# Two graph-attention layers: 128-wide state products issued earlier, and in 4 of 16 steps the mask and maxima added by VectorE from SBUF and one bank, the relu done by GpSimd

## What was changed

- In steps 9, 11, 13 and 15 of each layer TensorE writes no score bank. It writes the negated row maxima once for each half into a bank of its own (the bank of the first half is read by no step). VectorE adds mask (SBUF, bf16), column constant and that bank into a tile, and in a second instruction adds the relu. GpSimd makes the relu of these steps.
- The other 12 steps share three score banks.
- The 16 state products come before f1 in the first layer; in the second layer 8 of them come between the two halves and 8 before the second f1.
- ScalarE copies the column constants first, then f1, then the rest.
- Idle-filling products: from 10 to 5 between the halves of the second layer; ahead of the maxima from (7, 5) in both to (2, 2) in the first and (4, 4) in the second.

```diff
+ROW_STEPS = (9, 11, 13, 15)
+BANK_STEPS = tuple(u for u in range(STEPS) if u not in ROW_STEPS)
-WARM_START, ..., WARM_NORM, WARM_HALF = 21, 13, 7, 8, 2, 3, 20, 10
-WARM_MAXIMA, WARM_ROWS = (7, 5), 4
+WARM_START, ..., WARM_NORM, WARM_HALF = 21, 13, 7, 8, 2, 3, 20, 5
+WARM_MAXIMA, WARM_ROWS = ((2, 2), (4, 4)), 4
...
+        gw_sum = k_rows[:, 2:4, :].bitcast(F32)
...
         def score_bank(u):
-            return (4, 7)[u % 2] if u < T else (4, 7, 5, 6)[u % 4]
+            n = BANK_STEPS.index(u)
+            return (4, 7)[n % 2] if u < T else (4, 7, 6)[n % 3]
+        def less_top_bank(k, half):
+            return (wh_banks[k][2], f2_bank[0])[half]
...
# GpSimd
+            def row_relus(k):
+                pool.wait_ge(S["f1_ready"], 2 * (k + 1))
+                pool.wait_ge(S["fcol_saved"], WH_BANKS * (k + 1))
+                for u in ROW_STEPS:
+                    if u >= YBUFS:
+                        pool.wait_ge(S["gprob_ready"], k * STEPS + u - YBUFS + 1)
+                    pool.tensor_scalar(gy[:, u % YBUFS, :], f1row[:, halves[u // T]], fcol[:, u % T, 1:2], 0.0, ALU.add, ALU.max
+                                       ).then_inc(S["rowrelu_ready"], 1)
+            row_relus(0)
             deviations(0, 1)
+            row_relus(1)
...
# VectorE
                 def exponent(u):
                     y = gy[:, u % YBUFS, :]
+                    if u in ROW_STEPS:
...
+                        v.tensor_tensor(y, gw_sum[:, ROW_STEPS.index(u) % 2, :], y, ALU.add).then_inc(S["arg_ready"], 1)
+                        return
...
+                def masked_row(u):
+                    half, t = u // T, u % T
+                    dve.wait_ge(S["lesstop_psum"], 2 * k + half + 1)
+                    if u in ROW_STEPS[2:]:
+                        dve.wait_ge(S["arg_ready"], k * STEPS + u - 3)
+                    v.scalar_tensor_tensor(out=gw_sum[:, ROW_STEPS.index(u) % 2, :], in0=noedge_t[:, t, halves[half]],
+                                           scalar=fcol[:, t, 2:3], in1=psum[:, less_top_bank(k, half), :],
+                                           op0=ALU.add, op1=ALU.add).then_inc(S["wsum_ready"], 1)
...
                 for u in range(STEPS):
+                    if u + 1 in ROW_STEPS:
+                        masked_row(u + 1)
                     exponent(u)
...
# ScalarE (states: the copy of Wh out of its banks; columns: the copy of the column constants)
-                columns(0)
+                if k == 0:
+                    turn_in(2, bank_a[0])
+                    for b in range(WH_BANKS):
+                        columns(b)
+                    for h in range(2):
+                        f1_row(h)
+                else:
+                    f1_row(0)
+                    columns(0)
+                    states(0)
+                    turn_in(3, bank_a[1], (1,))
+                    for b in range(1, WH_BANKS):
+                        columns(b)
+                    f1_row(1)
...
-                for b in range(1, WH_BANKS):
-                    columns(b)
-                for b in range(WH_BANKS):
+                for b in range(k, WH_BANKS):
                     states(b)
...
-                    if u + RELUS_AHEAD < STEPS:
+                    if u + RELUS_AHEAD in BANK_STEPS:
                         relu(u + RELUS_AHEAD)
...
# TensorE, k == 0
                     for h in range(2):
                         f2_of(h)
+                    states_of(range(T))
                     for h in range(2):
                         f1_of(h)
# TensorE, k == 1
                     turn_out(2 + k, a_banks, (0,))
                     f2_of(0)
                     f1_of(0)
+                    pe.wait_ge(S["gout_ready"], 2 * k)
+                    states_of(tiles_of(0))
                     keep_warm(WARM_HALF, f1_bank[1])
                     turn_out(2 + k, a_banks, (1,))
                     f2_of(1)
+                    states_of(tiles_of(1))
                     f1_of(1)
...
# TensorE, scores
                     less_rows(b, top_row[:, halves[half]]).then_inc(S["gscore_ready"], 1)
+                    if u in (1, T):
+                        if half:
+                            pe.wait_ge(S["rowmax_done"], 2 * (k + 1) * T)
+                        mm(psum[:, less_top_bank(k, half), :], minus_s[:], top_row[:, halves[half]], start=True, stop=True
+                           ).then_inc(S["lesstop_psum"], 1)
...
-                        gat_scores(issued)
+                        if issued in BANK_STEPS:
+                            gat_scores(issued)
```

More of the change, by code:

```diff
@@ L46 @@
 TOP_AT = 5
+ROW_STEPS = (9, 11, 13, 15)
+BANK_STEPS = tuple(u for u in range(STEPS) if u not in ROW_STEPS)
 FIRSTS = (TH, TH + 1)
 NORM_FIRST = 3
-WARM_START, WARM_FOLD, WARM_QKV, WARM_TOPS, WARM_AHEAD, WARM_SCORES, WARM_NORM, WARM_HALF = 21, 13, 7, 8, 2, 3, 20, 10
-WARM_MAXIMA, WARM_ROWS = (7, 5), 4
+WARM_START, WARM_FOLD, WARM_QKV, WARM_TOPS, WARM_AHEAD, WARM_SCORES, WARM_NORM, WARM_HALF = 21, 13, 7, 8, 2, 3, 20, 5
+WARM_MAXIMA, WARM_ROWS = ((2, 2), (4, 4)), 4
 WEXT = D + 3
@@ L195, in score_bank, with last_in_bank @@
         def score_bank(u):
-            return (4, 7)[u % 2] if u < T else (4, 7, 5, 6)[u % 4]
+            n = BANK_STEPS.index(u)
+            return (4, 7)[n % 2] if u < T else (4, 7, 6)[n % 3]
+        def last_in_bank(u):
+            return max((m for m in BANK_STEPS if m < u and score_bank(m) == score_bank(u)), default=None)
+        def less_top_bank(k, half):
+            return (wh_banks[k][2], f2_bank[0])[half]
         def sums(k, half):
@@ L221, in build @@
                  "wh_psum wh_ready f2_ready f1_psum f1_ready fcol_saved alone_ready alone_psum alone_saved "
-                 "small less_one top_ready top_psum toprow_ready gscore_ready relu_ready arg_ready gprob_ready "
+                 "small less_one top_ready top_psum toprow_ready lesstop_psum wsum_ready rowrelu_ready gscore_ready relu_ready arg_ready gprob_ready "
                  "gpv_step gout_ready elu_out result_ready mask_in divided ctx_in rcp_ready spread_ready last_divided wo_ready gfold_ready").split()
@@ L680, in exponent @@
                 def exponent(u):
-                    dve.wait_ge(S["gscore_ready"], k * STEPS + u + 1)
-                    dve.wait_ge(S["relu_ready"], k * STEPS + u + 1)
                     y = gy[:, u % YBUFS, :]
+                    if u in ROW_STEPS:
+                        dve.wait_ge(S["wsum_ready"], k * len(ROW_STEPS) + ROW_STEPS.index(u) + 1)
+                        dve.wait_ge(S["rowrelu_ready"], k * len(ROW_STEPS) + ROW_STEPS.index(u) + 1)
+                        v.tensor_tensor(y, gw_sum[:, ROW_STEPS.index(u) % 2, :], y, ALU.add).then_inc(S["arg_ready"], 1)
+                        return
+                    dve.wait_ge(S["gscore_ready"], k * len(BANK_STEPS) + BANK_STEPS.index(u) + 1)
+                    dve.wait_ge(S["relu_ready"], k * len(BANK_STEPS) + BANK_STEPS.index(u) + 1)
                     v.scalar_tensor_tensor(out=y, in0=psum[:, score_bank(u), :], scalar=fcol[:, u % T, 2:3], in1=y,
                                            op0=ALU.add, op1=ALU.add).then_inc(S["arg_ready"], 1)
+                def masked_row(u):
[6 more added lines that the diff above has]
+                                           op0=ALU.add, op1=ALU.add).then_inc(S["wsum_ready"], 1)
                 def epilogue_steps(half):
@@ L882, in _ @@
             for k in range(2):
-                turn_in(2 + k, bank_a[k], (0, 1) if k == 0 else (1,))
                 def projected(b):
@@ L899, in states, with f1_row @@
                     a.copy(wh[:, tiles, 0:D], o[:, :, 0:D]).then_inc(S["wh_ready"], 1)
-                for h in range(2):
+                def f1_row(h):
                     act.wait_ge(S["f1_psum"], 2 * k + h + 1)
@@ L1331, in f1_of, with states_of @@
                     less_rows(f1_bank[h], alone_row[:, halves[h]]).then_inc(S["f1_psum"], 1)
+                def states_of(ts):
+                    for t in ts:
+                        b = wh_banks[k][t // PER_BANK]
+                        last = mm(psum[:, b, t % PER_BANK * WEXT:(t % PER_BANK + 1) * WEXT], hT[:, t * P:(t + 1) * P],
+                                  gw_s[:, k, :], start=True, stop=True)
+                        if t % PER_BANK == PER_BANK - 1 or t == T - 1:
+                            last.then_inc(S["wh_psum"], 1)
                 if k == 0:
@@ L1362, in gat_scores @@
                     half, t = u // T, u % T
-                    if u >= T + 4:
-                        pe.wait_ge(S["arg_ready"], k * STEPS + u - 3)
-                    elif u >= T + 2:
+                    b, before = score_bank(u), last_in_bank(u)
+                    if before is not None:
+                        pe.wait_ge(S["arg_ready"], k * STEPS + before + 1)
+                    elif b in f2_bank:
                         pe.wait_ge(S["rowmax_done"], 2 * (k + 1) * T)
-                    elif u >= 2:
```

(8 more changed lines are left out.)

## The computation

```python
Wh = jnp.einsum('bni,io->bno', h, W)              # per layer, 1024 x 128 per graph
f1 = Wh @ a1                                      # one number per node (row i)
f2 = Wh @ a2                                      # one number per node (column j)
e = leaky_relu(f1[:, :, None] + f2[:, None, :], negative_slope=0.2)
scores = jnp.where(adj > 0, e, NEG_BIG)
attention = softmax(scores, axis=2)               # 1024 x 1024 per graph
h_prime = jnp.einsum('bij,bjo->bio', attention, Wh)
# layer 2: x + elu(h_prime * mask);  layer 3: x + relu(h_prime)
```

## The kernel as it stood

| | before |
|---|---|
| time of the profiled execution | 314.77 us |
| its span (slowest of 8 cores; the cores 311.2 to 313.3) | 313.3 us |
| granted TensorE clock, mean of the cores | 0.992 to 1.0 |
| busy: PE / DVE / ACT / POOL | 296.1 / 221.2 / 175.1 / 51.1 us |
| share of the chain that ended last: PE / DVE / ACT | 68% / 14% / 4% |

### One profiled run, no edit

One profiled execution on the slowest core, in us unless ns is written; L12 is line 12 of the kernel. 1 busy time (PEld: TensorE's weight loads), 2 busy tenths in 40 slices (PEclk: granted clock), 3 DMA queues, 4 the chain that ended last, 5 costly groups with the idle time before them and its releaser, 6 DMA issues.

```text
span 313.3 us, 4810 instructions; the slowest of 8 cores (311.2 to 313.3 us)
## 1 busy us (share of the span) xinstructions
PE 296.1 (95%) x1659; PEld 124.0 (40%) x1659; DVE 221.2 (71%) x629; ACT 175.1 (56%) x306; POOL 51.1 (16%) x43
## 2 busy tenths in 40 slices
PE   8889899998999999999999999999999999899994
PEld 3434344444442222222222222224644658355573
DVE  2873666427678788888888887650786967968662
ACT  1314514343556446788887886784137794266860
POOL 3702965932200100000000000000240001100000
PEclk9999999999999999999999999999999999999999
DMA  6998107042003200000000000100000000000010
GB/s 177 320 329 228 51 1 267 0 92 47 1 0 90 65 0 3 2 0 3 3 2 3 0 3 2 34 20 0 2 0 0 0 3 0 0 2 0 1 37 33
DMA packets 5862, 14.24 MB, mean 45 GB/s; under 512 B 1087, under 2 KB 2370, under 8 KB 5838
## 3 DMA queue, kind: packets, MB, share of 16 engines
q1 hardware_dynamic: 5838, 13.93, 15.2%
HBM read 10.73 MB, written 0.52 MB: 36 GB/s over the span
## 4 chain that ended last, share of the span: by engine, by line
PE 68%; DVE 14%; DMA 5%; issue 5%; ACT 4%; SPq 3%; POOL 1%; DVEq 0%
PE banks L1410 10%; PE banks L1176 8%; PE banks L1078 7%; PE banks L1003 6%; PE banks L1148 6%; DMA q_rows<-maxrow 3%; PE banks L1317 3%; PE banks L958 3%; DVE h_parts L562 3%; PE banks L1155 2%; PE banks L992 2%; PE banks L1370 2%; DVE xn L469 2%; PE banks L1013 2%; SPq L285 2%
## 5 line engine op out<-in xcount | busy, mean ns | idle before, releaser
L875 ACT ACTIVATE work<-banks,shrink 128x512 f32<-128x512 f32 x128 | 79.0, 687 | 28.5 <-PE banks L1155 28.1
L562 DVE CUSTOM_DVE_ANT_0 h_parts<-banks,noedge 128x512 bf16<-128x512 f32 x128 | 81.3, 688 | 13.8 <-PE banks L1078 12.2
L1078 PE MATMUL banks<-k_rows,q_rows 48*128 48x512 f16 x128 | 42.6, 384 | 1.9 <-DVE rowmax L562 1.7
L1155 PE MATMUL banks<-q_rows,k_rows 50*128 50x512 f16 x128 | 41.6, 384 | 0.0
L1176 PE MATMUL banks<-work,vp 128*32 128x512 f32 x256 | 38.3, 605 | 0.4 <-ACT work L875 0.4
L360 POOL TENSOR_TENSOR rstd<-var,minus_half 128x4 f32<-128x4 f32 x8 | 8.0, 1014 | 167.3 <-DVE var L463 167.3
L1410 PE MATMUL banks<-wh,work 128*128 128x129 f32 x256 | 35.0, 285 | 0.0
L385 POOL TENSOR_SCALAR noedge_t<-stage 128x1024 bf16<-128x1024 int32 x8 | 30.1, 3760 | 21.8 <-DMA stage<-in_adj_t 21.3
L1410 PEld LDWEIGHTS banks<-wh,work 128*128 128x128 f32 x256 | 30.4, 191 | 5.3 <-issue 3.6
L686 DVE SCALAR_TENSOR_TENSOR work<-banks,fcol,work 128x512 f32<-128x512 f32 x32 | 23.2, 747 | 10.7 <-PE banks L1317 10.6
L1148 PE MATMUL banks<-noedge_t,identb_s 64*64 64x512 bf16 x128 | 25.8, 400 | 0.5
(11 more groups left out here) (192 smaller groups left out, 399.8 us busy)
## 6 DMA issues: line engine op xcount, KB each, us to landing
stage<-in_adj SPq DMA_DIRECT2D x8, 512.0 KB, 11.5
stage<-in_adj_t SPq DMA_DIRECT2D x8, 512.0 KB, 6.9
crossed<-noedge_t SPq DMA_DIRECT2D x2, 512.0 KB, 5.7
late_s<-in_late_pack SPq DMA_DIRECT2D x1, 995.5 KB, 16.7
gru_s<-in_gru_pack SPq DMA_DIRECT2D x1, 643.0 KB, 7.4
q_rows<-qp SPq DMA_DIRECT2D x6, 96.0 KB, 3.2
k_rows<-kp SPq DMA_DIRECT2D x6, 96.0 KB, 3.2
xs<-in_x SPq DMA_DIRECT2D x1, 512.0 KB, 5.0
```

The lines of the kernel that those rows point to most:

```text
L562: v.tensor_tensor_reduce(junk[:, n % 2, 0:HALF], psum[:, bank, :], noedge[:, t, halves[h]], 1.0, LOWEST, ALU.add, ALU.max, rowmax[:, h, hp ...
L875: a.activation(work[:, n % PROBS, :], psum[:, score_at(n), :], ACT.Exp, scale=shrink[:]).then_inc(S["prob_ready"], 1)
L1078: return mm(psum[:, slot_bank(slot_at[use]), :], q_rows[rows, hp, t * P:(t + 1) * P], k_rows[rows, hp, halves[h]], start=True, stop=True)
L1155: mm(psum[:, score_at(n), :], k_rows[rows, hp, kt * P:(kt + 1) * P], q_rows[rows, hp, halves[half]], start=False, stop=True, skip_group_ch ...
```

## On the chip

New time over old: 0.9929, so faster.

The changed kernel takes 312.71 us (median of 4 runs, 311.92 to 313.46) against 315.49 us before (4 runs, 315.16 to 315.91). The ratio of the two is 0.9929, 95% interval 0.9904 to 0.9954: faster by 0.7%, between 1.5 and 3.0 us. The profiled execution took 311.92 us, its span 310.1 us.

The account below looks back on a forecast made before the run. TensorE was taken to set the pace in the attention steps, with VectorE's added passes limiting the gain. Layers 0.4 + 1.3, preludes + 0.8 - 0.5, sum 2.0 us less: 313.4 us, range 311.8 to 315.2 us.

Parts of the forecast that it names:

- first prelude: Ahead of the first attention layer: f1 2 us later and ScalarE's copies and relus become the limit, 0.5 us more.
- first layer's steps: First layer's attention steps: products end near 266.0 us against 266.48 before, a gain of 0.4 us.
- second prelude: Ahead of the second layer: constants earlier, 8 of 12 idle-filling products remain, half the state products replace filling; 0.8 us less.
- second layer's steps: Second layer's attention steps: VectorE's finish is shorter by two operations, so about 1.3 us of gain remain.
- four steps without scores free 2.3 us of TensorE a layer: Attention steps: four save about 2.6 us a layer, less 0.32 us for the second half's new bank of maxima.
- VectorE's extra passes cap the second layer at 1.3 us: Second layer: VectorE's four more passes, about 0.73 us each, leave about 1.3 us of TensorE's 2.3 us saving.
- about 0.4 us remain in the first layer: First layer's second half: VectorE's last addition ends near 264.3 us, exponential and products follow, leaving 0.4 us gain.
- The rival's 1.5 us for this prelude: First prelude: ScalarE's longer work costs 1.5 us; part of the way to about 316.2 us, chance of slower 0.12.
- GpSimd slowing VectorE's passes, the rival: Attention loops: GpSimd's relus beside VectorE in SBUF slow its passes, both loops gain nothing; about 316.2 us, slower 0.12.

## Afterwards

### Why the prediction held in its sum and missed in its parts

The prediction was 2.0 us less, 313.4 us, range 311.8 to 315.2 us; the kernel took 312.71 us, 2.8 us less by the medians and 2.2 us by the ratio, 0.9929 (0.9904 to 0.9954). Its parts, against the traces of a core at the full clock:

| part | forecast, us | measured, us |
|---|---|---|
| first prelude | +0.5 | -0.1 |
| first layer's steps | -0.4 | -0.1 |
| second prelude | -0.8 | -1.1 (-0.3 on two cores at a low clock) |
| second layer's steps | -1.3 | -1.95 |
| sum | -2.0 | -3.3 (-2.4 on these two cores) |

The sum came near partly by luck. A core at the full clock gained 3.3 us in the four stages, 1.3 us more than forecast, and of this the low clock on some cores, which the prediction did not have, took 0.85 us on each of them.

**The main cause.** The gain comes from the second layer: 1.95 us from its steps without scores, where TensorE set the end before and after, and 1.1 us from its prelude. The same steps in the first layer gave 0.1 us, since there VectorE, with four more passes and the normalisation behind them, took over the end. With these steps in the second layer alone the kernel ran at 0.9908 of the time before (0.9885 to 0.9932), no worse than with them in both (0.9929); with the preludes alone at 0.9969, with the steps alone at 0.9955.

**That four steps without scores free 2.3 us of TensorE a layer, right.** The prediction took 0.54 to 0.69 us a step less one 0.32 us product. With the first layer left alone, the second layer's steps fell from 25.93 to 23.63 us, 2.30 us. In the change as made it was 1.95 us, since VectorE paused after the small operations of the maxima, without anything in the profile that held it (the next addition started 0.45 us after the start of the last of them, 0.08 us in the kernel that has these steps in the second layer alone), and TensorE waited.

**That VectorE's extra passes cap the second layer at 1.3 us, wrong.** The step that failed is the layout of VectorE's passes: it put them down at 0.73 us each, near their mean duration of 747 ns. In the trace they start 0.60 to 0.66 us apart when they run back to back (durations overlap the next start). VectorE's last addition there starts at 302.75 us, and TensorE ends at 305.6 us, so TensorE kept the pace; VectorE still waited 2.2 us at the closing reciprocal, 3.9 us before.

**That about 0.4 us remain in the first layer, too much, and the step was the wrong one.** The prediction ended VectorE's work with its last addition and let exponential and products follow. What closes the first layer is VectorE's own queue. Behind the last addition, which ended at 262.07 us, come statistics, GpSimd's power, the normalised tiles of the first half for the next layer, and only then the reciprocal of the second half. TensorE's sums were ready at 263.95 us and read at 265.66 us. Ahead of it stand the four added passes: before, VectorE had waited 3.3 us for TensorE in this half, 0.25 us of it at the reciprocal; after, 1.4 us, ahead of the first of these passes, and none behind. The passes, about 2.5 us, took up what TensorE's shorter work had freed. In the second layer the same passes left 2.2 us of waiting at the reciprocal; the statistics to normalised tiles, which only the first layer has ahead of it, take 3.7 us (261.99 to 265.66). How the first layer's loss divides between passes and normalisation is read from the traces; no run took one of them away alone. Putting the scores back into the first layer lengthened its stage by 0.12 us (25.93 against 25.81), and moving the reciprocal ahead of the normalised tiles made it start 1.68 us earlier after the first addition (24.14 against 25.82). Two errors, passes too long and the normalisation left out, nearly cancelled in the forecast: that its 0.4 us lie within 0.3 us of the measured 0.1 us is luck.

**The second prelude, right in kind and short by 0.3 us.** The prediction said that of twelve idle-filling products in the chain eight remain, and that the constants come earlier. With the twelve put back, the prelude was 0.86 us longer; the new order, with five fewer between the halves, gave the other 0.25 us.

**The first prelude, wrong in its sum.** The prediction had ScalarE's copies cost 0.5 us there. The new order alone does cost 0.66 us (14.64 us with the idle-filling products restored, 13.98 before): ScalarE's copy of f1, which ran beside the state products before, now lies in the chain, 0.60 us and the 0.06 us around it. What the prediction left out is that eight of the twelve idle-filling products went as well: 0.75 us back, to 13.89 us. With them gone ScalarE sets the end of this prelude, but two relus and three state copies took only 1.33 and 1.03 us in the chain; the prediction had given its 0.5 us without durations for them. The rival's 1.5 us for this prelude did not come either.

**GpSimd slowing VectorE's passes, the rival, did not come.** An addition of two SBUF tiles took 0.68 us beside GpSimd's relu and 0.68 us without it, and the first layer's steps were not longer.

**What the prediction didn't see: the clock.** VectorE's order leaves TensorE idle for 1.18 us between the first layer's last products and the next transposes, and 0.69 us more behind them. Two of eight cores then fell to the lower of TensorE's two levels (four fp32 products in 3.23 us where cores at 2.4 GHz need 1.98 us; the granted clock was 0.68 over 4 us on one of them), which cost them 0.85 us. With the preludes as before and the same steps four cores fell and lost 1.0 us; with the steps in the second layer alone, or with the preludes alone, none. With five idle-filling products in the gap none did either, and the second prelude was 15.1 us on all eight. Each of these counts is from one profiled execution of eight cores. The metric is the slowest core, so this is part of why the measured gain lies under the 3.3 us of an undisturbed core; how much of the median it is, stays open: with the gap filled the ratio was 0.9912 (0.9878 to 0.9946), which does not separate from 0.9929. The cores also start these layers up to 2.3 us apart (normalised tiles between 224.5 and 226.8 us after the change in the profiled execution, between 224.7 and 226.7 before), which hides a difference on single cores.

The Trainium skill, "TensorE: Matmul & The Clock Gate", "Part 1: The HAM clock gate", tells of two levels, 2.4 GHz when busy and 1.2 GHz when idle, and says that where the change comes depends on the moment and varies from run to run. The traces agree: of eight cores with the same program two fell, and 3.78 us against 1.98 us for four products is near the ratio of the levels.

### What to carry to other kernels

Before work is moved from the busiest engine to another, add up how long the other waits for it up to the end of the stage, and what that engine has to do there besides. Here VectorE had 3.3 us of such waits in one layer and 7.9 us in the other, for 2.5 us of added passes, and only the second had a long one, 3.9 us, at the very end: the first layer gained 0.1 us, the second 1.95. Lay back-to-back instructions of VectorE and ScalarE out by the distance of their starts, not by their mean duration. And when work is taken off TensorE in front of a wait of another engine, look at the granted clock core by core in the microseconds behind it: here five products that filled the gap did not lengthen the stage (15.1 us with and without them on a core at the full clock).

### What the runs showed of the hardware that was not expected

- Idle stretches of TensorE as short as 1.18 and 0.69 us, with four transposes between them, were followed by the low clock on 2, 3 or 4 of 8 cores; 1.60 and 0.69 us by the low clock on all 8; the 0.69 us alone, in the traces of four kernels (the one before, the preludes alone, the steps in the second layer alone, the gap filled), on none. Each is one profiled execution.
- The small fp32-to-bf16 copy of 128x4 took 0.31 to 0.32 us where it began in the last 0.3 us of a GpSimd relu, and it ended 0.02 to 0.04 us after that relu did, on all cores of the six kernels with such relus (core 0 of the kernel after: relu from 287.53 us for 2.00 us, copy from 289.24 us for 0.32 us). Without a relu beside it, it took 0.17 us, at the same place too in the kernel with the preludes alone, which has no such relus. The Trainium skill, "GPSIMD Engine Reference", says in "1. Specifications" and again in "8. Key points" that GpSimd and VectorE share their SBUF interfaces and contend when VectorE's instruction runs in a 2-port mode or reads two SBUF tensors. For two SBUF tensors no slowing was seen in these rows (0.68 us either way).
- A relu of 128x512 fp32 with a column operand (add, then max) took GpSimd 1,995 ns, and a subtraction of a constant on the same shape 1,507 ns.
- A pause of VectorE of 0.27 us with no releaser stood at the same instruction of the second layer on all cores of the five kernels that have steps without scores in both layers. It was absent, on all cores, in the one that has them in the second layer alone.
